# Reordering the setup of a two-layer graph network: needs of a search through TensorE, weight products and adjacency in another order

## The chip, the cores and the metric

One Trainium2 chip, one of its cores. The metric is the device time of one execution in microseconds (us); three runs of the kernel before gave 973.75, 974.02 and 976.36, median 974.02. The engines are named as in the profile: PE is TensorE, PEld its weight loads, DVE is VectorE, ACT is ScalarE, POOL is GpSimd, SP is SyncE. Each runs its own queue of instructions in order, and they wait for each other through semaphores.

## What is computed

`x` is 64 x 128 x 512 (B batches, L features, N = 512 nodes), `adj` is 128 x 128. The first layer is a graph convolution whose adjacency comes from `x` itself:

```python
x_norm = xn / norm(xn)                       # xn: nodes x batches x features
mean_sim = einsum('nbl,mbl->nm', x_norm, x_norm) / B      # 512 x 512
A = mean_sim where among the k = 153 largest of its row (self left out), else 0
deg = A.sum(axis=0);  dinv = where(deg > 0, rsqrt(deg), 0)
An = dinv[:, None] * A * dinv[None, :]
out = einsum('sd,sbl->dbl', An, einsum('nbl,lo->nbo', xn, adj)) + bias
x = layernorm(x + out)
```

The second layer builds two kernels over the 128 rows of each batch from `z_l = h W_lang^T` and `z_g = h W_grav^T` (one of normalised dot products, one of Gaussian distances), mixes them, applies them to `h W_V^T`, and multiplies by `W_O^T`; then a second residual and layernorm. The kernel multiplies `W_lang` and `W_grav` each with itself once ("upper products", as only the blocks from the diagonal on are kept) and `W_V` with `W_O` ("vo product"), so that the loop over batches needs fewer matmuls.

## The kernel before

Every matrix that needs more than 16 bits is held as a high and a low part in float16, and a product of two such matrices is three matmuls (`three`, lines 261 to 266: high times high at L264, high times low at L265, low times high at L266). The high part is a copy on ScalarE, the low part a subtraction on VectorE or GpSimd.

The program has four stages. **Gram matrix:** 16 chunks of `x` are normalised and multiplied, rows 0 and 1 of four row blocks first, then rows 2 and 3. **Setup:** the stage of this change, about 110 to 204 us. **Loop:** 16 groups of four batches; group 0 stands ahead of the loop as `body(0)`. **Tail:** the last group.

In the setup TensorE's queue is written out by hand (L846 to L899). The pieces in it:

- `turn_weight(i, j)` (L640): four float32 matmuls that transpose and scale a piece of weight i (1 is W_grav, 0 is W_lang) into bank 4 or 5. It waits until ScalarE has emptied the piece before last (`wn_out`). ScalarE then takes the high part (`turned_high`, L1050), `less_high` (L650) subtracts it in PSUM by one matmul, and ScalarE takes the rest (`turned_low`, L1054).
- `upper_product(i, d)` (L658): 12 matmuls into bank d (i = 1), after all four pieces are turned. `upper_out` (L1058) scales them out, `upper_high` (L1068) makes the high half `u_h`, and GpSimd's `upper_low` (L426) the low half `u_l`.
- `vo_product(d)` (L628): 12 matmuls of 512 columns into bank d; `vo_out` (L1072) takes the result and its squares. In the kernel before the last, d = 3, waits until the upper product has left its bank, and stands far behind it.
- `degrees(rows)` (L834): column sums of the adjacency A as matmuls with one moving column, in bank 7.
- `mix_nodes(0, b)` (L679): 12 matmuls, the adjacency times one batch of group 0. The first two batches are made k by k, each k after VectorE's `an_l[k]`.
- `first_turn(b)` (L693): four transposes of the normed h of one batch.

VectorE finds the 153 largest of each row by `pick(pair, ...)` (L1321 to L1458), two row blocks at a time: three counts above a guessed cut, then the largest eight of what is still needed (`NEED`), then a loop whose number of rounds comes from the largest need over all 128 partitions. That maximum over partitions is made in two ways: for pair 0 by two transposes on TensorE (L598 to L603) into bank 6, reduced by VectorE from PSUM; for pair 1 by GpSimd's `partition_all_reduce` (L425), read from SBUF:

```python
dve.wait_ge(s["most_ready"], pair + 1)
needs = bank[6][0:1, 0:2 * P] if pair == 0 else most[0:1, :]
dve.tensor_reduce(extra_f[0:1, pair:pair + 1], needs, AX.X, ALU.max).then_inc(ps, 1)
```

After the search `keep` (L1460) writes A, degrees follow, ScalarE takes their root (L1100), VectorE the factors (L1513 to L1524), TensorE transposes them (L871 to L874), and VectorE scales A row by row (L1541); ScalarE copies each row to its high half (L1107), VectorE subtracts for the low half (L1545, L1548). Then VectorE makes some constants and the vo scale (L1552 to L1575), ScalarE adds the bias to each mix (`add_bias`, L1032), GpSimd adds the residual (L435), VectorE takes statistics (L1599), ScalarE the roots and the norm (`first_roots`, `first_norm`), and `first_turn`, the low half of the turned h (L1781) and `body(0)` follow.

Of the kernel before, what the change touches and what calls it, by code (L numbers as in the profile page):

```python
# [25 lines left out]
ALU = mybir.AluOpType  # L26
ACT = mybir.ActivationFunctionType
AX = mybir.AxisListType
ABSMAX = bass.bass_isa.ReduceOp.absmax

P = 128
EXPONENT = 0x7F800000
# [8 lines left out]
def build(nc, x, adj, bias, wlT, wgT, wv, woT, gate, log_sigma, out):  # L41
# [39 lines left out]
    with ExitStack() as ctx:  # L81
        def sb(name, shape, dt=F32):
            return ctx.enter_context(nc.sbuf_tensor(name, shape, dt))
# [58 lines left out]
        guess = sb("guess", [P, 9 + 3 * COUNTS, 2])  # L142
        row_stats = sb("row_stats", [P, 2, 6])
        row_mv = sb("row_mv", [P, 2, 2])
        most = sb("most", [P, 2])
        extra_f = sb("extra_f", [1, 2])
        extra_i = sb("extra_i", [1, 4], I32)
        stats = sb("stats", [P, GB, 6])
# [200 lines left out]
        def _(pool):  # L349
# [53 lines left out]
            def low(dst, raw, hi, pieces, done):  # L403
                n = dst.shape[1]
                for i in range(pieces):
                    mine = slice(i * n // pieces, (i + 1) * n // pieces)
                    last = pool.tensor_tensor(dst[:, mine, :], raw[:, mine, :], hi[:, mine, :], ALU.subtract)  # L407
                last.then_inc(done, 1)
# [12 lines left out]
            for b in range(GB):  # L421
                pool.wait_ge(s["xw_h_ready"], b + 1)
                low(xw_l[:, b, :, :], first_xw[:, b, :, :], xw_h[:, b, :, :], 2, s["xw_l_ready"])
            pool.wait_ge(s["need_ready"], 2)
            pool.partition_all_reduce(most[:], guess[:, 5, :], P, ABSMAX).then_inc(s["most_ready"], 1)  # L425
            def upper_low(n, i):  # L426
                pool.wait_ge(s["w_h_ready"], 3 + n)
                low(u_l[i], u_raw[i], u_h[i], BLOCKS // 2, s["w_l_ready"])

            pool.wait_ge(s["an_l_ready"], KB)  # L430
            upper_low(0, 1)

            def residual(g, slot, b):
                pool.wait_ge(s["mixed"], g * GB + (b + 1))
# [53 lines left out]
        def _(pe):  # L488
# [99 lines left out]
            pe.wait_ge(s["magn_x"], 1)  # L588
            pe.transpose(bank[4][0:8, 0:P], magn[:], ident[:]).then_inc(s["magn_all_ready"], 1)

            for c in range(NC):
                gram(c, range(2, KB), first=(c == 0), last=(c == NC - 1))
                if c == 1:

                    pe.wait_ge(s["magn_root"], 2)
                    pe.matmul(bank[4][:, 0:8], ones[0:8, :], magn_diag[:], start=True,
                              stop=True).then_inc(s["magn_all_ready"], 1)
                if c == 9:  # L598
                    pe.wait_ge(s["need_ready"], 1)
                    pe.wait_ge(s["S_ready"], 5)  # L600
                    for t in range(2):
                        mm = pe.transpose(bank[6][0:1, t * P:(t + 1) * P], guess[:, 5, t:t + 1], ident[:])
                    mm.then_inc(s["most_ready"], 1)  # L603

            def project_x(g, b, xh, xl, to=None):

# [21 lines left out]
            def vo_product(d):  # L628
                pe.wait_ge(s["w_l_ready"], 2)
                wait(pe, s["xw_h_ready"], d)  # L630
                if d == KB - 1:
                    pe.wait_ge(s["u_out"], OUT_OF_ROW[-1])
                for f in range(KB):
                    mm = three(pe, bank[d][:], vo_h[0][:, f, d * P:(d + 1) * P], vo_l[0][:, f, d * P:(d + 1) * P],
                               vo_h[1][:, f, :], vo_l[1][:, f, :], start=(f == 0), stop=(f == KB - 1))
                mm.then_inc(s["vo_ps"], 1)
# [13 lines left out]
            def less_high(i, j):  # L650
                pe.wait_ge(s["wn_h_ready"], (1 - i) * KB + j + 1)
                pe.matmul(bank[4 + j % 2][:], ident_neg, wn_h[i][:, j, :], start=False, stop=True,
                          skip_group_check=True).then_inc(s["wn_rest"], 1)
# [3 lines left out]

            def upper_product(i, d):  # L658
                pe.wait_ge(s["wn_out"], (2 - i) * KB)
                if i and d < KB - 1:  # L660
                    pe.wait_ge(s["vo_out"], d + 1)
                elif i:
                    pe.wait_ge(s["xw_h_ready"], KB)
                elif d == KB - 1:
                    pe.wait_ge(s["vo_steps"], 4)
                for j in range(KB):
                    mm = three(pe, u_bank[i][d][:, 0:NODES - d * P],
                               wn_h[i][:, j, d * P:(d + 1) * P], wn_l[i][:, j, d * P:(d + 1) * P],
                               wn_h[i][:, j, d * P:], wn_l[i][:, j, d * P:], start=(j == 0), stop=(j == KB - 1))
                mm.then_inc(s["m_ps"], 1)  # L670
# [189 lines left out]
            less_high(1, 2)  # L860
            less_high(1, 3)
            vo_product(2)
            for d in range(KB):
                upper_product(1, d)
            turn_weight(0, 0)
            turn_weight(0, 1)
            degrees(range(2, KB))
            less_high(0, 0)
            less_high(0, 1)

            pe.wait_ge(s["dinv_ready"], 1)  # L871
            for k in range(KB):
                mm = pe.transpose(bank[6][:, k * P:(k + 1) * P], dinv_rep[:, k, :], ident[:])
            mm.then_inc(s["dinv_ps"], 1)  # L874
            vo_product(3)

            for k in range(KB):
                for b in range(2):
                    mix_nodes(0, b, range(k, k + 1))
            pe.wait_ge(s["vo_magn_ready"], KB)  # L880
            pe.transpose(bank[7][0:KB, 0:P], vo_magn[:, 0:KB], ident[:]).then_inc(s["vo_turned"], 1)
            turn_weight(0, 2)
            turn_weight(0, 3)
            mix_nodes(0, 2)
            less_high(0, 2)
            less_high(0, 3)
            pe.wait_ge(s["vo_steps"], 3)
            pe.matmul(bank[7][:, 0:KB], ones[0:KB, :], vo_diag[:], start=True, stop=True).then_inc(s["vo_turned"], 1)
            mix_nodes(0, 3)
# [17 lines left out]
        def _(act):  # L907
# [184 lines left out]
            turned_low(1, 3)  # L1092
            vo_out(1)
            vo_out(2)
            for d in range(KB):
                upper_out(1, d)
            turned_high(0, 0)
            turned_high(0, 1)
            act.wait_ge(s["deg_in"], 1)
            act.activation(deg_t[:], deg_m[:], ACT.Sqrt).then_inc(s["deg_root"], 1)  # L1100
            turned_low(0, 0)
            turned_low(0, 1)
            vo_out(3)

            for i in range(KB):
                act.wait_ge(s["an_f"], i + 1)
                act.activation(an_h[:, i, :], A[:, i, :], ACT.Copy).then_inc(s["an_h_ready"], 1)  # L1107
            upper_high(1)

            act.preload_act_table_set("natural_log_exp_and_others")  # L1110

# [101 lines left out]
            act.wait_ge(s["d_ready"], 1)  # L1213
            add_bias(0, 0)
            add_bias(0, 1)
            turned_high(0, 2)
            turned_high(0, 3)
            first_roots(0, 0)
            add_bias(0, 2)
            turned_low(0, 2)  # L1220
            turned_low(0, 3)
            first_norm(0, 0, 0)
            first_norm(0, 0, 1)
            add_bias(0, 3)
# [27 lines left out]
        def _(dve):  # L1252
# [68 lines left out]
            def pick(pair, n, between=lambda: None):  # L1321
# [100 lines left out]
                    n += 2  # L1422

                dve.wait_ge(s["most_ready"], pair + 1)
                needs = bank[6][0:1, 0:2 * P] if pair == 0 else most[0:1, :]
                dve.tensor_reduce(extra_f[0:1, pair:pair + 1], needs, AX.X, ALU.max).then_inc(ps, 1)
                n += 1
                dve.wait_ge(ps, n)
# [111 lines left out]
            for i in range(KB):  # L1540
                dve.scalar_tensor_tensor(A[:, i, :], A[:, i, :], dinv_col[:, i:i + 1], bank[6][:], ALU.mult,  # L1541
                                         ALU.mult).then_inc(s["an_f"], 1)
                if i:
# [9 lines left out]
            dve.wait_ge(cs, 1)  # L1553
            dve.scalar_tensor_tensor(c1(ALPHA_C), c1(ALPHA_C), pw[:, 4:5], pw[:, 5:6], ALU.mult,
                                     ALU.mult).then_inc(s["d_ready"], 1)
            vt = s["vo_steps"]
            dve.wait_ge(s["vo_turned"], 1)
            dve.tensor_reduce(vo_top[:], bank[7][0:KB, 0:P], AX.X, ALU.max).then_inc(vt, 1)
# [290 lines left out]
```

## Time and profile before

| | us |
|---|---|
| median of three runs | 974.02 |
| lowest, highest | 973.75, 976.36 |
| the profiled execution | 975.82 |
| its span, first to last instruction | 974.1 |
| TensorE busy | 927.9 (95%) |
| VectorE busy | 735.7 (76%) |
| ScalarE busy | 525.0 (54%) |
| GpSimd busy | 311.9 (32%) |
| mean granted TensorE clock | 0.988 of full |

The last row is a share: TensorE runs at 2.4 GHz or, when the throttle grants half, at 1.2 GHz. A mean of 0.988 over 974 us is some 23 us at half. Busy shares are averages over stages with different limits; what a stage is bound by is read from its own windows, waits and timeline.

### The profile page before, as it was taken

What the parts mean: (1) busy time and instruction counts of PE and PEld (TensorE: products, weight loads), DVE (VectorE), ACT (ScalarE), POOL (GpSimd) and SP (SyncE); (2) the same over time, 40 slices, a digit from 0 to 9 for tenths busy, and PEclk for the clock granted to TensorE, in tenths of its full rate; (3) what the DMA queues carried; (4) which work ended last, traced back from release to release, by engine and by line L of the source; (5) the groups of instructions that cost most, each with busy time, mean ns of one, the idle gap of its engine ahead of it and who ended that gap; (6) DMA issues with size and microseconds to landing.
All of it is one profiled execution on the core that took longest, in us unless ns stands there. A gap on an engine that the chain in (4) does not pass through costs nothing.

```text
span 974.1 us, 18755 instructions
## 1 busy us (share of the span) xinstructions
PE 927.9 (95%) x6858; PEld 543.4 (56%) x6858; DVE 735.7 (76%) x1650; ACT 525.0 (54%) x911; POOL 311.9 (32%) x396
## 2 busy tenths in 40 slices
PE   3999999899999999999999999999999999999994
PEld 3777786455555555555555546464646464646451
DVE  5787497557787878787877777777777877786866
ACT  6787746575454555555545454545454545453531
POOL 3677372235140404040405050505050505050410
PEclk9999999899999999999999999999999999999997
DMA  6464120010313131222131313131222222121211
GB/s 261 176 212 156 62 88 14 31 44 2 87 52 80 53 78 59 72 63 80 49 92 37 106 27 104 31 98 38 92 43 86 47 82 58 71 43 43 43 44 43
DMA packets 85857, 71.80 MB, mean 74 GB/s; under 512 B 64704, under 2 KB 64832, under 8 KB 83776
## 3 DMA queue, kind: packets, MB, share of 16 engines
q1 hardware_dynamic: 85824, 71.38, 24.5%
q8 instruction: 18, 0.29, 0.1%
q14 instruction: 15, 0.12, 0.0%
HBM read 38.86 MB, written 16.78 MB: 57 GB/s over the span
## 4 chain that ended last, share of the span: by engine, by line
issue 51%; PE 17%; POOL 13%; DVE 12%; ACT 5%; POOLq 1%; DMA 1%; DVEq 0%; ACTq 0%
POOL arena L435 6%; PE bank L527 2%; PE bank L264 2%; POOL arena L440 2%; PE bank L534 2%; PE bank L533 2%; PE bank L265 2%; PE bank L266 2%; ACT arena L1122 2%; POOL arena L474 1%; POOL part_rest L455 1%; DVE stats L1599 1%; ACT arena L1127 1%; PE bank L497 1%; POOL rn_parts L457 1%
## 5 line engine op out<-in xcount | busy, mean ns | idle before, releaser
L264 PE MATMUL bank<-arena 128*128 128x512 f16 (+2 forms) x1056 | 292.9, 302 | 9.1 <-DVE arena L1770 5.9
L265 PE MATMUL bank<-arena 128*128 128x512 f16 (+2 forms) x1056 | 292.2, 301 | 0.0
L266 PE MATMUL bank<-arena 128*128 128x512 f16 (+2 forms) x1056 | 292.1, 301 | 0.0
L264 PE MATMUL pair<-arena 128*128 128x512 f16 (+1 forms) x400 | 152.0, 380 | 0.0
L265 PE MATMUL pair<-arena 128*128 128x512 f16 (+1 forms) x400 | 151.7, 380 | 0.0
L266 PE MATMUL pair<-arena 128*128 128x512 f16 (+1 forms) x400 | 151.4, 379 | 0.0
L264 PEld LDWEIGHTS bank<-arena 128*128 128x128 f16 x1056 | 103.3, 98 | 74.2 <-DVE arena L1770 7.7
L266 PEld LDWEIGHTS bank<-arena 128*128 128x128 f16 x1056 | 103.6, 98 | 63.7 <-issue 1.4
L457 POOL TENSOR_TENSOR sq_parts<-cf,zero 128x4 bf16<-128x4 f32 x16 | 3.3, 208 | 421.7 <-DVE cf L1700 421.7
L265 PEld LDWEIGHTS bank<-arena 128*128 128x128 f16 x1056 | 103.5, 98 | 53.5 <-issue 0.8
L1133 ACT ACTIVATE arena<-bank 128x512 f16<-128x512 f32 x64 | 38.1, 596 | 141.5 <-PE bank L266 141.5
L435 POOL TENSOR_TENSOR arena<-arena 128x512 f32<-128x512 f32 x64 | 81.1, 1267 | 34.2 <-ACT arena L1039 33.9
L1653 DVE SCALAR_TENSOR_TENSOR arena<-bank,arena 128x512 f16<-128x512 f32 x64 | 44.0, 689 | 54.5 <-ACT arena L1133 54.5
L440 POOL TENSOR_TENSOR arena<-arena 128x512 f16<-128x512 f32 x60 | 69.4, 1157 | 44.7 <-ACT arena L1127 42.7
L399 POOL TENSOR_TENSOR arena<-arena 128x2048 f16<-128x2048 f32 x15 | 61.2, 4082 | 19.6 <-ACT arena L930 19.6
L266 PEld LDWEIGHTS pair<-arena 128*128 128x128 f16 x400 | 39.4, 99 | 47.1 <-issue 1.4
L264 PEld LDWEIGHTS pair<-arena 128*128 128x128 f16 x400 | 39.4, 99 | 44.0 <-issue 1.4
L265 PEld LDWEIGHTS pair<-arena 128*128 128x128 f16 x400 | 39.4, 99 | 41.3 <-issue 1.1
L1122 ACT ACTIVATE arena<-arena,ln 128x512 f32<-128x512 f32 x64 | 51.3, 805 | 17.8 <-DVE ln L1625 17.8
L407 POOL TENSOR_TENSOR arena<-arena 128x256 f16<-128x256 f32 x50 | 35.6, 748 | 63.3 <-ACT arena L1070 30.7
L1599 DVE BATCH_NORM_STATS2 stats<-arena 128x6 f32<-128x512 f32 x64 | 44.1, 690 | 9.6 <-POOL arena L435 9.5
L1133 ACT ACTIVATE arena<-pair 128x512 f16<-128x512 f32 x64 | 38.2, 597 | 23.3 <-PE pair L266 21.6
(336 smaller groups left out, 1917.3 us busy)
## 6 DMA issues: line engine op xcount, KB each, us to landing
arena<-in_x SPq DMA_DIRECT2D x33, 1024.0 KB, 5.5
out_dram<-arena SPq DMA_DIRECT2D x15, 1024.0 KB, 4.3
arena<-in_w_grav_t SPq DMA_DIRECT2D x1, 1024.0 KB, 7.3
arena<-in_w_lang_t SPq DMA_DIRECT2D x1, 1024.0 KB, 5.3
arena<-in_w_v SPq DMA_DIRECT2D x1, 1024.0 KB, 8.0
arena<-in_w_o_t SPq DMA_DIRECT2D x1, 1024.0 KB, 7.6
out_dram<-arena SPq DMA_DIRECT2D x4, 256.0 KB, 2.4
arena<-arena SPq DMA_TRANSPOSE x60, 3.2
```

What stands on the lines that cost most here:

```text
L264: pe.matmul(dst, ah, bh, start=start, stop=False)
L265: pe.matmul(dst, ah, bl, start=False, stop=False)
L266: return pe.matmul(dst, al, bh, start=False, stop=stop)
L399: pool.tensor_tensor(xn_l[:, o, :], xc[c % SLOTS], xn_h[:, o, :], ALU.subtract).then_inc(s["xn_l_ready"], 1)
L407: last = pool.tensor_tensor(dst[:, mine, :], raw[:, mine, :], hi[:, mine, :], ALU.subtract)
L435: pool.tensor_tensor(y[:, b, :], y[:, b, :], xg[slot][:, b, :], ALU.add).then_inc(s["y_ready"], 1)
L440: pool.tensor_tensor(h_l[:, b, :], h[slot][:, b, :], h_h[:, b, :], ALU.subtract).then_inc(s["hl_ready"], 1)
L527: mm = pe.matmul(bank[r][:, 0:NODES - r * P], xh[:, mine], xh[:, r * P:], start=begin, stop=(end and r == KB - 1))
L1122: act.activation(h[slot][:, b, :], y[:, b, :], ACT.Identity, scale=ln1[:, 3, b:b + 1], bias=ln1[:, 4, b:b + 1]).then_inc(s["h_ready"], 1)
L1133: act.activation(z_h[i][:, E_ORDER[n], :, :], bank[n][:].rearrange("p (b n) -> p b n", b=GB), ACT.Copy, scale=U_DOWN).then_inc(done, 1)
L1599: dve.bn_stats(stats[:, b, :], y[:, b, :]).then_inc(s["stat1_steps"], 1)
L1653: dve.scalar_tensor_tensor(z_l[i][:, e, :, :], bank[n][:].rearrange("p (b n) -> p b n", b=GB), U_DOWN, z_h[i][:, e, :, :], ALU.mult, ALU.s ...
```

## The change

The maximum need of the second search goes through two TensorE transposes as that of the first, placed behind `vo_product(2)`, and GpSimd's reduction is gone. On TensorE `vo_product(3)` moves ahead of the upper product of W_grav, the degrees ahead of the first two turned pieces of W_lang, and the other two pieces from behind the first mixes to ahead of them. On ScalarE `vo_out(3)` moves ahead of `upper_out`, the root ahead of the turned pieces, `upper_high(1)` ahead of the high halves of the adjacency, and the last two turned pieces between those halves. The low half `u_l[1]` is made by one VectorE instruction behind the adjacency, not by five of GpSimd. `first_roots(0, 0)` stands behind `add_bias(0, 2)`.

```diff
 # GpSimd
-            pool.wait_ge(s["need_ready"], 2)
-            pool.partition_all_reduce(most[:], guess[:, 5, :], P, ABSMAX).then_inc(s["most_ready"], 1)
             def upper_low(n, i):
                 pool.wait_ge(s["w_h_ready"], 3 + n)
+                pool.wait_ge(s["w_l_ready"], 2 + n)
                 low(u_l[i], u_raw[i], u_h[i], BLOCKS // 2, s["w_l_ready"])
-
-            pool.wait_ge(s["an_l_ready"], KB)
-            upper_low(0, 1)
...
 # TensorE
+            def needs_along(pair):
+
+                pe.wait_ge(s["need_ready"], pair + 1)
+                for t in range(2):
+                    mm = pe.transpose(bank[6][0:1, t * P:(t + 1) * P], guess[:, 5, t:t + 1], ident[:])
+                mm.then_inc(s["most_ready"], 1)
...
             def vo_product(d):
                 pe.wait_ge(s["w_l_ready"], 2)
                 wait(pe, s["xw_h_ready"], d)
-                if d == KB - 1:
-                    pe.wait_ge(s["u_out"], OUT_OF_ROW[-1])
...
                 pe.wait_ge(s["wn_out"], (2 - i) * KB)
-                if i and d < KB - 1:
+                if i:
                     pe.wait_ge(s["vo_out"], d + 1)
-                elif i:
-                    pe.wait_ge(s["xw_h_ready"], KB)
...
             vo_product(2)
+            pe.wait_ge(s["xw_h_ready"], KB)
+            needs_along(1)
+            vo_product(3)
             for d in range(KB):
                 upper_product(1, d)
+            degrees(range(2, KB))
             turn_weight(0, 0)
             turn_weight(0, 1)
-            degrees(range(2, KB))
-            less_high(0, 0)
-            less_high(0, 1)
 
             pe.wait_ge(s["dinv_ready"], 1)
             for k in range(KB):
                 mm = pe.transpose(bank[6][:, k * P:(k + 1) * P], dinv_rep[:, k, :], ident[:])
             mm.then_inc(s["dinv_ps"], 1)
-            vo_product(3)
+            less_high(0, 0)
+            less_high(0, 1)
+            turn_weight(0, 2)
+            turn_weight(0, 3)
 
             for k in range(KB):
                 for b in range(2):
                     mix_nodes(0, b, range(k, k + 1))
             pe.wait_ge(s["vo_magn_ready"], KB)
             pe.transpose(bank[7][0:KB, 0:P], vo_magn[:, 0:KB], ident[:]).then_inc(s["vo_turned"], 1)
-            turn_weight(0, 2)
-            turn_weight(0, 3)
-            mix_nodes(0, 2)
             less_high(0, 2)
             less_high(0, 3)
+            mix_nodes(0, 2)
...
 # ScalarE
             vo_out(2)
+            vo_out(3)
             for d in range(KB):
                 upper_out(1, d)
+            act.wait_ge(s["deg_in"], 1)
+            act.activation(deg_t[:], deg_m[:], ACT.Sqrt).then_inc(s["deg_root"], 1)
             turned_high(0, 0)
             turned_high(0, 1)
-            act.wait_ge(s["deg_in"], 1)
-            act.activation(deg_t[:], deg_m[:], ACT.Sqrt).then_inc(s["deg_root"], 1)
+            upper_high(1)
             turned_low(0, 0)
             turned_low(0, 1)
-            vo_out(3)
-
-            for i in range(KB):
+
+            def an_high(i):
                 act.wait_ge(s["an_f"], i + 1)
                 act.activation(an_h[:, i, :], A[:, i, :], ACT.Copy).then_inc(s["an_h_ready"], 1)
-            upper_high(1)
+
+            an_high(0)
+            an_high(1)
+            turned_high(0, 2)
+            an_high(2)
+            turned_high(0, 3)
+            an_high(3)
...
             add_bias(0, 0)
             add_bias(0, 1)
-            turned_high(0, 2)
-            turned_high(0, 3)
-            first_roots(0, 0)
-            add_bias(0, 2)
             turned_low(0, 2)
             turned_low(0, 3)
+            add_bias(0, 2)
+            first_roots(0, 0)
             first_norm(0, 0, 0)
...
 # VectorE
-                needs = bank[6][0:1, 0:2 * P] if pair == 0 else most[0:1, :]
+                needs = bank[6][0:1, 0:2 * P]
...
+            dve.wait_ge(s["w_h_ready"], 3)
+            dve.wait_ge(s["w_l_ready"], 2)
+            dve.tensor_tensor(u_l[1], u_raw[1], u_h[1], ALU.subtract).then_inc(s["w_l_ready"], 1)
+
             vt = s["vo_steps"]
```

## Rows read from the trace of the kernel before

**Rows 1.** Windows by stage: stretch, length, busy us per engine, then granted clock, DMA share, GB/s.

```profile
165.60:167.10 1.50, 0.00 (x0) 0.00 (x0) 1.47 (x5) 0.60 (x1) 0.00 (x0) 1.00 0.00 0
...
168.80:175.60 6.80, 5.72 (x18) 2.56 (x18) 4.52 (x16) 1.29 (x3) 0.00 (x0) 0.50 0.43 154
175.60:179.00 3.40, 1.00 (x5) 0.26 (x3) 0.47 (x1) 2.33 (x5) 0.00 (x0) 1.00 0.00 0
179.00:182.40 3.40, 3.02 (x8) 1.10 (x9) 3.31 (x6) 1.87 (x4) 0.00 (x0) 0.51 0.00 0
...
957.30:964.10 6.80, 5.30 (x12) 1.64 (x12) 3.66 (x6) 0.37 (x1) 0.00 (x0) 0.50 0.00 1
```

**Rows 2.** Chain of waits, 171 to 178 us: start, length, work.

```profile
171.19 1.12 PE bank L873 x4
...
177.98 0.53 ACT arena L1107
```

**Rows 3.** Timeline of VectorE, the searches: start, length, instruction, idle time before it.

```profile
133.08 0.40 DVE L1426 TENSOR_REDUCE extra_f<-bank 1x1 f32<-1x256 f32 x1
...
154.69 0.21 DVE L1396 TENSOR_SCALAR guess<-guess 128x2 f32<-128x2 f32 x1
...
160.97 0.14 DVE L1426 TENSOR_REDUCE extra_f<-most 1x1 f32<-1x2 f32 x1 [1.49 <-POOL most L425]
...
166.39 1.29 DVE L1464 SCALAR_TENSOR_TENSOR arena<-arena 128x512 f32<-128x512 f32 x2
```

**Rows 4.** Timeline of TensorE from the first degrees to the first body.

```profile
148.41 1.84 PE L840 MATMUL bank<-ones,arena 128*128 128x1 f32 x16
...
157.06 0.38 PE L264 MATMUL bank<-arena 128*128 128x512 f16 x1
...
163.59 2.00 PE L646 MATMUL bank<-arena 128*128 128x128 f32 x16
...
167.14 2.09 PE L840 MATMUL bank<-ones,arena 128*128 128x1 f32 x16 [1.55 <-DVE arena L1464]
...
172.09 0.63 PE L264 MATMUL pair<-arena 128*128 128x512 f16 x1
...
179.38 0.58 PE L264 MATMUL bank<-arena 128*128 128x512 f16 x1 [2.78 <-DVE arena L1545]
...
186.06 0.27 PE L881 MATMUL bank<-ident,vo_magn 128*4 128x128 f32 x1
...
196.57 1.04 PE L697 MATMUL bank<-ident,arena 128*128 128x128 f32 x8
...
204.40 0.38 PE L264 MATMUL bank<-arena 128*128 128x512 f16 x1 [0.41 <-issue]
```

**Rows 5.** Timeline of ScalarE: high halves, upper cast, turned remainders, first norm.

```profile
177.89 1.13 ACT L1107 ACTIVATE arena<-arena 128x512 f16<-128x512 f32 x2
...
181.72 1.25 ACT L1070 ACTIVATE arena<-arena 128x1280 f16<-128x1280 f32 x1
...
192.73 1.07 ACT L1056 ACTIVATE arena<-bank 128x512 f16<-128x512 f32 x2
193.68 1.52 ACT L1122 ACTIVATE arena<-arena,ln 128x512 f32<-128x512 f32 x2
```

**Rows 6.** Timeline of VectorE after the search.

```profile
174.17 1.41 DVE L1541 SCALAR_TENSOR_TENSOR arena<-arena,dinv_col,bank 128x512 f32<-128x512 f32 x2
178.53 0.69 DVE L1545 TENSOR_TENSOR arena<-arena 128x512 f16<-128x512 f32 x1 [2.96 <-ACT arena L1107]
...
186.36 0.28 DVE L1558 TENSOR_REDUCE vo_top<-bank 4x1 f32<-4x128 f32 x1 [3.51 <-PE bank L881]
...
189.86 1.28 DVE L1599 BATCH_NORM_STATS2 stats<-arena 128x6 f32<-128x512 f32 x2
...
192.78 0.16 DVE L1625 SCALAR_TENSOR_TENSOR ln<-mv,ln 128x2 f32<-128x2 f32 x1
```

**Rows 7.** Timeline of GpSimd, 183 to 190 us.

```profile
183.13 3.19 POOL L407 TENSOR_TENSOR arena<-arena 128x256 f16<-128x256 f32 x5 [22.19 <-ACT arena L1070]
186.59 2.50 POOL L435 TENSOR_TENSOR arena<-arena 128x512 f32<-128x512 f32 x2 [0.27 <-ACT arena L1039]
```

More of the change, by code:

```diff
@@ L28 @@
 AX = mybir.AxisListType
-ABSMAX = bass.bass_isa.ReduceOp.absmax
 P = 128
@@ L144, in build @@
         row_mv = sb("row_mv", [P, 2, 2])
-        most = sb("most", [P, 2])
         extra_f = sb("extra_f", [1, 2])
@@ L598, in _ @@
                 if c == 9:
-                    pe.wait_ge(s["need_ready"], 1)
                     pe.wait_ge(s["S_ready"], 5)
-                    for t in range(2):
-                        mm = pe.transpose(bank[6][0:1, t * P:(t + 1) * P], guess[:, 5, t:t + 1], ident[:])
-                    mm.then_inc(s["most_ready"], 1)
+                    needs_along(0)
             def project_x(g, b, xh, xl, to=None):
```

## The prediction

> **What bounds the kernel now.** I read the page first: TensorE is busy for nearly the whole span, and the late part of the program repeats one loop that TensorE fills; the change touches nothing in it. So I looked for the slices before the loop where TensorE stands or is slow. The windows by stage [rows 1] show that place: TensorE stands from 165.6 to 167.1 (1.5 us without an instruction), runs at a granted clock of 0.50 (1.2 of 2.4 GHz) from 168.8 to 175.6, is busy for little of 175.6 to 179.0, and is at half clock again to 182.4. The same happens once more in the tail at 957.3. The chain of waits [rows 2] names who holds it: TensorE's transposes of the node factors at 171.19, then a copy of ScalarE at 177.98. The timelines say why.
>
> VectorE runs the second search. It knows its needs at 154.69, but reads their maximum at 160.97 after a wait of 1.49 for GpSimd's reduction; the first search took the same maximum out of PSUM with no wait [rows 3]. It hands over its first new row from 166.39. TensorE by then has done the upper product (from 157.06) and two turned pieces (163.59, 2.00 us), and stands 1.55 until the degrees start at 167.14 [rows 4]. ScalarE can make the high halves of the adjacency only from 177.89, since the last weight product (from 172.09, at half clock) stands before them in its queue, as `vo_out(3)` [rows 4, 5]. VectorE has the scaled row at 174.17 and its remainder at 178.53 [rows 6]. So the mix starts at 179.38, 2.78 late, and ends at 186.06 [rows 4]; from there VectorE's vo scale, the statistics, the norms, the transposes of h and the first body at 204.40 follow one another.
>
> **The change part by part,** on the clock of the profiled execution.
>
> *Search, product, degrees.* The needs now go through two TensorE transposes, behind `vo_product(2)`. TensorE gets there at 157.06, after the needs are known (154.69), so it doesn't wait, and the maximum is in PSUM before VectorE wants it at 160.97 - 1.49 = 159.48. The wait of 1.49 goes; the reduction reads 256 values from PSUM (0.40) and not 2 from SBUF (0.14), so the search ends about 1.2 to 1.3 earlier, and its rows come at about 165.8. Two transposes cost some 0.2. The upper product takes 163.59 - 157.06 = 6.53 for 12 matmuls each of 512, 384, 256 and 128 columns, so one of 512 columns takes 0.218 at full clock. Then `vo_product(3)`, 12 of these: 2.6. It had to wait for the upper product's banks and no longer does. TensorE is free for the degrees at 157.06 + 0.2 + 2.6 + 6.53 = 166.4, later than the rows at 165.8. So of the 1.2 won in the search only 167.14 - 166.4 = 0.74 arrives: TensorE is late next. At full clock and without standing, the degrees take 1.84 as at 148.41 and not 2.09: their sum comes **1.0** earlier [rows 3, 4].
>
> A rule speaks against this step. The Trainium skill, GPSIMD Engine Reference, "When to use GPSIMD", lists the cross-partition reduce among what only GpSimd can do; by it the wait would stay and the gain would be about 0.7 less. The first search's read from PSUM [rows 3] decides for the transposes.
>
> *Roots and factors.* Two turned pieces (2.0) now lie between the degrees and the four factor transposes; they fill TensorE while ScalarE takes the root and VectorE makes the factors, 1.96 us in the trace (from 167.14 + 2.09 to the transposes at 171.19), so they are covered: both end at about 170.2. The transposes then run at full clock: eight of h take 1.04, so four take some 0.6, where they took 1.12 at half. The scaled row comes 1.0 + **0.5** earlier, at 172.7 and not 174.17 [rows 2, 4, 6].
>
> *High halves.* ScalarE's `vo_out(3)` is now long done at 161.5. Before the first high half stand two turned copies, the cast `upper_high(1)` (1.25) and two remainders (1.1); these end at 172.9, the scaled row at 173.45, so the row decides. VectorE's first remainder starts at 173.45 + 0.6 + 0.1 = 174.15 in place of 178.53, **4.4** earlier. The other two turned pieces now stand on TensorE ahead of the mix, and wait for the remainders at 172.4 and 172.9; they end at 174.3, before the mix may start at 179.38 - 4.4 = 175.0. They thus leave the mix, where 1.8 of them lay after 186.06. ScalarE's two copies for them lie between high halves 2, 3 and 4, which come every 1.3 and have room for 0.6 more [rows 4 to 6].
>
> *Mix.* 24 matmuls of 0.218 are 5.2, where half clock made them 6.7: **1.5** more. The mix ends at 180.2, 5.9 earlier [rows 4]. VectorE is free for the vo scale only after the subtraction that it takes over from GpSimd. The trace has no 128x1280 subtraction on VectorE: 2.5 times the 0.69 of a 128x512 one is 1.7, and GpSimd's 3.19 is the other end. I take 1.7, by the row of the same engine. It starts at 178.5, and ends at 180.2, when the wait for 180.45 was due anyway: nothing, with no cover to spare. On GpSimd it ended just ahead of the first residual at 186.59 [rows 6, 7]; it has to leave that queue, else it would hold residuals that now start at 180.7.
>
> *Norms.* The statistics at 189.86 move with the mix to 184.0. Their factors were ready at 192.94, but the norm started at 193.68, behind two turned remainders [rows 5, 6]. These now run before. **0.6 to 0.7** more. The rest, norms, transposes of h, their low halves, the first body, hangs on this chain: the body at 204.40 - 6.5 = 197.9.
>
> **Sum:** 1.0 + 0.5 + 2.9 (the high halves no longer behind the product) + 1.5 + 0.65 = **6.5**. The 1.8 of the turned pieces isn't added: it lies on TensorE, and the chain through the statistics is later there, so TensorE will stand some 2.4 before the third transpose of h (191.7 to 194.1 of the new time). With it the most that the stretch can give is about 7.7. The profiled execution took 975.82 (span 974.1), 1.8 above the median of 974.02. 975.82 - 6.5 = 969.3, and of the median **967.5**.
>
> **Rivals.**
> *A, the clock falls in the new gaps.* The change opens two: about 1.4 us at 171.1, while TensorE waits for a turned remainder, and 2.4 at 191.7. For: in this trace the clock fell behind 1.5 us of standing followed by thin degrees, and behind 2.4 of standing [rows 1]. Against: in the new order dense work lies close around each gap. A half-clock mix gives back the 1.5 and a half-clock last product and body 1.0 to 1.7. With one of them the gain is about 5.1, time **968.9**; with both 3.5, 970.5. Chance 0.28. The Trainium skill, TensorE: Matmul & The Clock Gate, "What's actually happening", says that the monitor behind the clock runs freely and does not start with the kernel; by that rule the same program may fall into either case, and the trace, being one execution, cannot show it.
>
> *B, VectorE becomes the bound.* If the moved subtraction takes GpSimd's 3.19, it ends 1.2 after the vo maximum is due, and the statistics, which have 0.8 over the residual, come 1.2 later: gain 5.3, **968.7**. For it: no slack ahead. Against: VectorE's rows are quick. Chance 0.1.
>
> *C, the change doesn't do what it says:* `needs_along` is late and VectorE waits as before, for TensorE. TensorE is there 2.4 ahead of VectorE, and a delay only counts beyond the 0.6 by which TensorE is late itself. If all of the 1.49 stayed, the gain would be 5.5 to 5.8, 968.4. Chance 0.05.
>
> *D, slower.* TensorE stays at half clock from the 171.1 gap through the mixes and products that follow, because the two turned pieces that lay between the mixes, and kept it busy there, are gone. Each us of dense work at half clock loses 0.5. It decides from 13 us on (no gain); slower by 0.3% needs 19. Three of the longest half-clock stretch [rows 1] in a row, 20.4 us, lose 10.2: 974.0 - 6.5 + 10.2 = **977.7**. Against it: after 3 to 7 us of matmuls each half-clock stretch of this trace ended. Chance 0.03.
>
> **How the numbers follow.** Forecast 0.54, A 0.28, B 0.1, C 0.05, D 0.03. Low end: the 7.7 that TensorE could give and another us that the tail's half clock may take or leave, 965.2. High end: both gaps cold and some of B, a gain of 2.8, 971.2. A measurement can tell about 0.3% (2.9 us) from no change: faster means under 971.1. All of the forecast, B and C and most of A lie there: 0.91; 0.06 same; 0.03 slower.
>
> **What would show it.** Degrees at 166.4 with no idle time before them; transposes of the factors near 170.2 at a clock of 1.0; mix from 175.0, 24 matmuls in 5.2; statistics at 184.0; the first body at 197.9, and from there the same 770 us to the end. Wrong it would be if TensorE waits at the turned pieces past 175, if ScalarE's first high half comes after 174.5, if the windows show 0.50 from 172 on, or if the body starts later than 201.

## The result and the profile after

Eight runs of each kernel gave 969.06 us (968.91 to 971.95) for the changed kernel and 975.71 (973.75 to 977.37) for the kernel before, whose eight include the three that the forecast knew: a ratio of 0.9951, 95% interval 0.9933 to 0.9969. The change makes it faster, by 0.5%. The forecast was 967.5 with a range of 965.2 to 971.2. The profiled execution of the changed kernel took 968.98, its span is 967.2, so 6.9 shorter than that of before.

All times of the setup below are counted from the moment when VectorE knows the needs of the second search, since the stage ahead of it, which the change leaves alone, took 0.53 less in this execution: 154.69 in [rows 3], 154.16 here. The timeline of VectorE after:

```profile
154.16 0.21 DVE L1397 TENSOR_SCALAR guess<-guess 128x2 f32<-128x2 f32 x1
...
158.86 0.40 DVE L1427 TENSOR_REDUCE extra_f<-bank 1x1 f32<-1x256 f32 x1
...
172.23 1.40 DVE L1542 SCALAR_TENSOR_TENSOR arena<-arena,dinv_col,bank 128x512 f32<-128x512 f32 x2
173.67 0.69 DVE L1546 TENSOR_TENSOR arena<-arena 128x512 f16<-128x512 f32 x1
...
177.91 1.49 DVE L1559 TENSOR_TENSOR arena<-arena 128x1280 f16<-128x1280 f32 x1
180.00 0.28 DVE L1563 TENSOR_REDUCE vo_top<-bank 4x1 f32<-4x128 f32 x1 [0.60 <-PE bank L879]
...
183.49 1.27 DVE L1604 BATCH_NORM_STATS2 stats<-arena 128x6 f32<-128x512 f32 x2
...
190.18 0.69 DVE L1604 BATCH_NORM_STATS2 stats<-arena 128x6 f32<-128x512 f32 x1 [2.88 <-POOL arena L429]
...
195.95 1.28 DVE L1786 TENSOR_TENSOR arena<-pair,arena 128x512 f16<-128x512 f32 x2
```

The reduction from PSUM has no idle time before it where [rows 3] had 1.49. The remainder at 173.67 follows the scaled row directly, where [rows 6] had 2.96 of waiting for ScalarE. The moved subtraction (1.49) is over 0.60 before VectorE goes on: it is covered. The timeline of TensorE after:

```profile
156.53 0.38 PE L589 MATMUL bank<-ident,guess 128*1 128x128 f32 x2
...
165.86 1.90 PE L834 MATMUL bank<-ones,arena 128*128 128x1 f32 x16
167.62 2.03 PE L642 MATMUL bank<-arena 128*128 128x128 f32 x16
169.71 0.66 PE L868 MATMUL bank<-ident,rinv_rep 128*128 128x128 f32 x4
170.20 0.59 PE L648 MATMUL bank<-arena 128*128 128x512 f16 x2
172.07 2.02 PE L642 MATMUL bank<-arena 128*128 128x128 f32 x16 [1.28 <-ACT arena L1052]
174.51 0.38 PE L262 MATMUL bank<-arena 128*128 128x512 f16 x1 [0.42 <-DVE arena L1546]
...
179.69 0.27 PE L879 MATMUL bank<-ident,vo_magn 128*4 128x128 f32 x1
...
193.58 1.36 PE L691 MATMUL pair<-ident,arena 128*128 128x128 f32 x8 [2.18 <-ACT arena L1125]
...
198.41 0.38 PE L262 MATMUL bank<-arena 128*128 128x512 f16 x1
```

From 156.5 to 170.8 TensorE hardly stands; the mix runs from 174.51 to 179.69, 5.2 for its 24 matmuls where [rows 4] had 6.7. Before the third transpose of h it stands 2.18. The windows by stage (busy us per engine, then the granted clock, DMA share, GB/s) show what that gap does:

```profile
165.60:168.40 2.80, 2.80 (x31) 2.80 (x29) 0.64 (x4) 0.71 (x4) 0.00 (x0) 1.00 0.32 118
...
172.20:175.60 3.40, 2.98 (x22) 2.21 (x22) 3.33 (x6) 2.51 (x6) 0.00 (x0) 1.00 0.00 0
...
191.00:195.00 4.00, 1.77 (x13) 1.11 (x12) 1.29 (x8) 3.24 (x8) 0.00 (x0) 0.99 0.73 262
195.00:198.00 3.00, 3.00 (x20) 2.36 (x18) 2.64 (x8) 2.06 (x7) 0.00 (x0) 0.50 0.00 0
```

The two half-clock stretches of [rows 1] ahead of the body are gone, and a new one lies behind the new gap, at 195 to 198. The last low half of h is done at 195.95 + 1.28 = 197.23, but the last upper product, at half clock, ends only as the body starts at 198.41.

The same marks in both executions, from the known need on:

| mark | before | after | earlier by | forecast |
|---|---|---|---|---|
| degrees' sum at VectorE | 14.58 | 13.63 | 0.95 | 1.0 |
| first scaled row | 19.48 | 18.07 | 1.41 | 1.5 |
| mix starts | 24.69 | 20.35 | 4.34 | 4.4 |
| mix ends | 31.37 | 25.53 | 5.84 | 5.9 |
| statistics | 35.17 | 29.33 | 5.84 | 5.9 |
| last low half of h done | 49.61 | 43.07 | 6.54 | 6.5 |
| first body | 49.71 | 44.25 | 5.46 | 6.5 |

The span is 6.9 shorter: 0.53 ahead of the stage, 5.46 in it, and 0.91 in the 770 us behind it, where TensorE's last matmuls run partly at half clock in either kernel, for 6.8 us before [rows 1] and for 3.4 after.

### The profile page after: what moved, and what is told of

It is laid out like the page before. It is cut to its first block, busy times and chain, and to the rows that moved or that the text cites. A ratio compares the mean times of both kernels' runs of the same rounds, so it can differ in the third digit from the quotient of the medians.

```text
span 967.2 us, 18752 instructions
## 1 busy us (share of the span) xinstructions
PE 923.8 (96%) x6860; PEld 542.9 (56%) x6860; DVE 736.9 (76%) x1651; ACT 525.3 (54%) x911; POOL 308.6 (32%) x390
## 4 chain that ended last, share of the span: by engine, by line
issue 51%; PE 18%; POOL 13%; DVE 11%; ACT 5%; POOLq 1%; DMA 0%; DVEq 0%; ACTq 0%
POOL arena L429 6%; PE bank L521 2%; PE bank L262 2%; POOL arena L434 2%; PE bank L264 2%; PE bank L263 2%; PE bank L527 2%; PE bank L528 2%; POOL arena L468 2%; ACT arena L1125 1%; POOL part_rest L449 1%; ACT arena L1130 1%; DVE stats L1604 1%; PE bank L491 1%; POOL rn_parts L451 1%
## 5 line engine op out<-in xcount | busy, mean ns | idle before, releaser
L1035 ACT ACTIVATE arena<-bank,bias_c,col 128x512 f32<-128x512 f32 x32 | 25.0, 784 | 44.3 <-PE bank L264 44.3
```

Of the source, the lines that this page charges most:

```text
L1035: act.activation(y[:, b, :], bank[b][:], ACT.Identity, scale=c1(ALPHA_C), bias=bias_c[:]).then_inc(s["mixed"], 1)
```

## The experiments

The forecast's marks are borne out up to the last low half of h, but two questions are open: how much of the 5.46 is the order and how much the clock, and what the new gap costs. "Unread" matmuls below write a bank that nobody reads before it is overwritten; they only keep TensorE busy, and `fill(n, ...)` is n of them, of 512 columns each. Ratios are to the kernel before, run beside the edits on the same chip: its median was 973.65 beside e1 to e4 and 973.60 beside e5 to e8 on one chip, and 973.22 beside e9 to e12 on another, over 28, 24 and 20 runs.

Bodies are counted from the known need, each in one profiled execution. Executions of the same order at the same clock agree within 0.02 (44.25 and 44.27 for the changed kernel, 43.16 and 43.16 for e2 and e12).

**e1, the changed kernel again.** No edit.

> The changed kernel as it is, a second time, so that the others can be set against it on the same chip. If the place where the clock falls belongs to the program, the profile again shows 0.50 from about 195 to 198.3 and the first body at 198.4. If it belongs to the execution, the half-clock stretch lies elsewhere or is missing, and the body starts between 197.2 (hT ready) and 198.5. Time 969, some runs up to 972.

Measured: 969.49 (968.56 to 972.24, 11 runs), ratio 0.9962 (0.9946 to 0.9978). The windows again have half clock behind the gap:

```profile
191.00:194.00 3.00, 0.82 (x6) 0.42 (x4) 0.91 (x7) 2.37 (x6) 0.00 (x0) 1.00 0.81 279
194.00:198.00 4.00, 3.95 (x24) 3.05 (x24) 2.90 (x8) 2.82 (x9) 0.00 (x0) 0.57 0.14 53
```

The need is known at 154.02 and the body starts at 198.29: 44.27, as the first time. In both executions the clock falls there; the start of the fall differs by some tenths.

**e2, the gap filled.**

```diff
             upper_product(0, 1)
+            fill(9, bank[6], wn_h[0][:, 0, 0:P], wn_h[0][:, 0, :])
             first_turn(2)
```

> Nine matmuls whose result nobody reads stand in the gap of 2.2 us ahead of the third transpose of h; the output is unchanged. If half clock behind that gap delays the first body, the clock stays at 1.00, the last upper product takes 2.0 and not 3.6, the body starts at 197.3 and not 198.4, and the time is 1.1 below the changed kernel. If the low halves of hT hold the body anyway, the body and the time stay within 0.2.

Measured: 968.28 (966.99 to 968.54, 6 runs), ratio 0.9939 (0.9918 to 0.9960); 1.2 under e1's median. The windows, then the first scaled row, the start of the mix and the first body:

```profile
191.00:194.00 3.00, 2.77 (x15) 1.19 (x14) 1.24 (x8) 1.93 (x6) 0.00 (x0) 1.00 0.74 242
194.00:198.00 4.00, 3.54 (x34) 2.84 (x35) 2.89 (x8) 3.95 (x11) 0.00 (x0) 1.00 0.21 80
```

```profile
172.55 1.41 DVE L1547 SCALAR_TENSOR_TENSOR arena<-arena,dinv_col,bank 128x512 f32<-128x512 f32 x2
...
174.83 0.38 PE L262 MATMUL bank<-arena 128*128 128x512 f16 x1 [0.42 <-DVE arena L1551]
...
197.63 0.38 PE L262 MATMUL bank<-arena 128*128 128x512 f16 x1 [0.41 <-issue]
```

The need is known at 154.47, so the body comes at 43.16, 1.09 earlier than without the fill, right behind the last low half of h (43.07). So the new gap cost 1.09 through the clock.

**e3, the kernel before with its gaps filled.**

```diff
+            fill(6, bank[6], wn_h[1][:, 0, 0:P], wn_h[1][:, 0, :])
             degrees(range(2, KB))
             less_high(0, 0)
             less_high(0, 1)
+            fill(4, bank[6], wn_h[1][:, 0, 0:P], wn_h[1][:, 0, :])
...
             vo_product(3)
+            pe.wait_ge(s["wn_out"], KB + 1)
+            fill(12, bank[4], wn_h[1][:, 0, 0:P], wn_h[1][:, 0, :])
```

> The kernel before, with 22 matmuls whose result nobody reads in its three gaps (6 ahead of the degrees, 4 ahead of the factor transposes, 12 ahead of the mix); the output is unchanged. It tells the share of the clock from the share of the order. By my sum: the last weight product takes 2.6 and not 4.3, the mix 5.2 and not 6.7, the search's wait and the product ahead of the high halves stay: mix from 177.4, body near 201, about 3.4 below the kernel before. If the clock is nearly all of the gain: 6 below. If the order is all of it: within 0.5 of before.

Measured: 970.96 (970.35 to 971.90, 12 runs), ratio 0.9965 (0.9951 to 0.9980). The clock is 1.00 through the setup. The scaled row, ScalarE's first high half, the mix and the body:

```profile
172.51 1.41 DVE L1549 SCALAR_TENSOR_TENSOR arena<-arena,dinv_col,bank 128x512 f32<-128x512 f32 x2
...
174.53 1.13 ACT L1115 ACTIVATE arena<-arena 128x512 f16<-128x512 f32 x2
...
176.01 0.38 PE L264 MATMUL bank<-arena 128*128 128x512 f16 x1 [0.19 <-DVE arena L1553]
...
199.42 0.38 PE L264 MATMUL bank<-arena 128*128 128x512 f16 x1 [0.41 <-issue]
```

The need is known at 153.75 and the body starts at 199.42: 45.67, where the kernel before had 49.71. The half-clock stretches of that execution thus cost 4.04; I had expected 3.4. By the medians they cost 2.7, as the profiled execution is one of the longer ones. Nothing of the order was changed. The kernel before, in the 28 runs beside these, went from 970.64 to 978.11; with its gaps filled it stays within 1.6 at the low end of that.

**e4, the search's part alone, in the old order.** GpSimd's reduction goes, `needs_along(1)` stands behind `vo_product(2)`, all else is as before.

> The kernel before with the search's part alone: the maximum need of the second search goes through TensorE, all else in the old order. By my sum the degrees start 1.2 to 1.3 earlier, as TensorE is free at 165.8 in the old order, so the body comes 1.2 to 1.3 earlier where the clock falls as before, and up to 4.5 earlier where the shorter standing keeps it at full. If the search isn't on the path: within 0.3 of before.

Measured: 970.47 (968.85 to 975.92, 12 runs), ratio 0.9978 (0.9958 to 0.9997). The times again lie wide, and by the clock: the seven runs from 968.85 to 970.60 have a mean granted clock of 0.993 or 0.994, the five from 971.69 to 975.92 one of 0.988 to 0.991. In the profiled execution the clock happened to stay at 1.00, although TensorE stood for the whole of

```profile
172.00:174.50 2.50, 0.01 (x1) 0.00 (x0) 1.25 (x3) 2.36 (x5) 0.00 (x0) 1.00 0.00 0
```

and the body came at 44.43 (153.73 to 198.16), as early as the changed kernel's 44.25, and 5.28 before that of the kernel before, where I had expected at most 4.5. So a standing of 2.8 may leave the clock alone and one of 2.2 may not.

**e5, e4 with its gaps filled.** 6 unread matmuls ahead of the factor transposes and 11 ahead of the mix.

> The old order with the search's part alone, and 17 matmuls whose result nobody reads in its two gaps (6 ahead of the factor transposes, 11 ahead of the mix); the output is unchanged. It asks whether the order is worth anything once the clock can't fall. If the gain is the search and the clock: the wide spread of the search's part alone (968.9 to 975.9) closes to about 969 to 970, and the first body comes 1.2 to 1.3 after that of the changed kernel with its gap filled. If the order itself holds 2.9 of the gain, as my sum had it: 971 or more.

Measured: 969.21 (968.11 to 969.80, 8 runs), ratio 0.9959 (0.9943 to 0.9975). The spread closed. The scaled row, the mix and the body:

```profile
171.41 1.41 DVE L1555 SCALAR_TENSOR_TENSOR arena<-arena,dinv_col,bank 128x512 f32<-128x512 f32 x2
...
174.91 0.38 PE L264 MATMUL bank<-arena 128*128 128x512 f16 x1 [0.40 <-DVE arena L1559]
...
198.30 0.38 PE L264 MATMUL bank<-arena 128*128 128x512 f16 x1 [0.41 <-issue]
```

The body comes at 44.45 (153.85 to 198.30): 1.22 before e3, which is the search, and 1.29 behind e2, which is the order. At full clock the order holds 1.3, not 2.9.

**e6, GpSimd's reduction back in e2.**

> The changed kernel with its gap filled, and GpSimd's reduction back for the second search. By my sum VectorE waits 1.4 to 1.5 again, its rows come 1.2 to 1.3 later, but TensorE needed 0.6 to 0.7 of that for itself and loses the two transposes (0.2): the degrees start 0.7 later, and so does the body; +0.7 to the filled kernel. If the whole wait lies on the path: +1.3. If the search is hidden: 0.

Measured: 968.16 (967.07 to 972.52, 7 runs), ratio 0.9945 (0.9927 to 0.9963). The profile is of the longest of these, 972.52: TensorE stood 0.79 ahead of the degrees, and the clock was 0.50 from about 168.8 to 175.6, so its body (46.17) doesn't answer the question. The rows came 1.3 later and the degrees 0.72 later.

**e7, the last weight product late in e2.**

```diff
             needs_along(1)
-            vo_product(3)
...
             less_high(0, 0)
             less_high(0, 1)
+            vo_product(3)
             turn_weight(0, 2)
```

The product's waits for its bank return, and on ScalarE `vo_out(3)` and `upper_high(1)` go back too, as the cast overwrites the product's operand; the changed kernel could move the cast only because it moved the product.

> The changed kernel with its gap filled, and the last weight product back behind the degrees, on TensorE and on ScalarE (the cast of the upper product has to go back behind it too, since it overwrites the product's operand). All at full clock. By my sum, in which this product ahead of the high halves costs 2.9: +2.9. If 1.7 of the 2.9 was half clock: the mix starts 1.2 to 1.6 later, the degrees 2.6 earlier on TensorE but with the rows later than that, so the factors 0.6 earlier: +0.6 to +1.2.

Measured: 971.07 (970.34 to 972.64, 12 runs), ratio 0.9973 (0.9959 to 0.9986). The profile fell into half clock from about 166 to 173, with TensorE standing 1.86 ahead of the degrees. 2.8 over e2, and the body at 47.65; but order and clock are mixed again, so e9 takes them apart.

**e8, the roots first in e2.** `first_roots(0, 0)` ahead of `add_bias(0, 2)`, and both ahead of the turned remainders, on ScalarE.

> The changed kernel with its gap filled, and the first roots ahead of the third bias and the two turned remainders on ScalarE, as before. The norm of the first batch then starts behind a bias of 0.76 and two remainders of 1.08, of which 0.82 lies in ScalarE's idle time: +1.0 to the filled kernel (my sum had 0.65). If the norm isn't on the path: 0.

Measured: 968.54 (967.69 to 971.86, 11 runs), ratio 0.9951 (0.9936 to 0.9965). By time it can't be told from e2. In the profile the body comes at 43.89 (154.26 to 198.15), 0.73 after e2. That is near my term of 0.65; the 1.0 of the expectation was too much.

**e9, e7 with the stands filled** (8 unread matmuls ahead of the degrees, 5 ahead of the mix).

> The changed kernel with its gap filled and the last weight product late, once more, now with 8 unread matmuls where TensorE then stands ahead of the degrees and 5 ahead of the mix, so that the clock can't fall there. What is left is the place of the product in the queues. By the first sum (2.9 for it): first body at 46.0 after the need is known, against 43.16 in the filled kernel, and 971. If most of the 2.9 was half clock: body at 44.1 to 44.5, time 0.9 to 1.3 above the filled kernel.

Measured: 969.32 (967.65 to 971.09, 12 runs), ratio 0.9956 (0.9939 to 0.9973). The body comes at 44.58 (153.57 to 198.15): the place of the product, with the cast, is worth 1.42. Of these, 1.12 are there at the start of the mix (21.48 against 20.36); the other 0.30 is one small VectorE instruction behind it, the scale's 4x4 one, which took 1.32 here and 1.02 in e2. ScalarE takes the product's result right ahead of the first high half:

```profile
172.31 0.60 ACT L1081 ACTIVATE arena<-pair 128x512 f32<-128x512 f32 x1 [1.72 <-PE pair L264]
172.94 0.63 ACT L1083 ACTIVATE arena<-arena 128x512 f32<-128x512 f32 x1
...
173.56 1.13 ACT L1114 ACTIVATE arena<-arena 128x512 f16<-128x512 f32 x2
```

The runs of e9 lie in two groups, 967.7 to 968.6 and 970.1 to 971.1. The profiled one (968.02) is of the first. Five of the six runs of the second group have a mean clock of 0.991 or 0.992 and not 0.993 or 0.994, so in them the clock fell somewhere; where, and why the sixth (970.58 at 0.994) is long, stays open.

**e10, e6 with 4 unread matmuls ahead of the degrees.**

> The changed kernel with its gap filled and GpSimd's reduction back, with 4 unread matmuls where TensorE then stands ahead of the degrees. By the first sum, with the clock at full: degrees 0.7 later, first body 0.7 later (43.9 after the need is known), time 0.7 above the filled kernel. If the search also counts in full: 44.4.

Measured: 968.34 (967.74 to 970.22, 7 runs), ratio 0.9957 (0.9940 to 0.9975). The degrees are 0.82 and the body 0.88 later than in e2 (44.04, from 154.05 to 198.09), with the clock at full: of the 1.2 to 1.4 that the search gains, 0.9 arrives in the new order, and 1.22 in the old one (e3 against e5). The median doesn't show the 0.9.

**e11, the moved subtraction back on GpSimd, early.**

```diff
+            upper_low(0, 1)
+
             def residual(g, slot, b):
...
-            dve.wait_ge(s["w_h_ready"], 3)
-            dve.wait_ge(s["w_l_ready"], 2)
-            dve.tensor_tensor(u_l[1], u_raw[1], u_h[1], ALU.subtract).then_inc(s["w_l_ready"], 1)
```

> The changed kernel with its gap filled, and the low half of the upper product back on GpSimd, as soon as its high half is there and not behind the adjacency. VectorE is then free 1.5 earlier, while the wait for the vo maximum, 0.6 behind it, stays. By my sum (the subtraction is covered): the statistics and the body within 0.1 of the filled kernel. If VectorE is the bound (rival B): up to 1 earlier. If the two engines hinder each other while VectorE scales the adjacency: up to 1 later.

Measured: 968.76 (967.84 to 969.77, 8 runs), ratio 0.9951 (0.9933 to 0.9970). The body comes at 44.04 (154.22 to 198.26), 0.88 later than in e2. GpSimd subtracts for 3.18 from 171.58; in the same time VectorE's steps are long:

```profile
171.58 3.18 POOL L405 TENSOR_TENSOR arena<-arena 128x256 f16<-128x256 f32 x5 [17.18 <-ACT arena L1073]
```

```profile
171.76 0.51 DVE L1544 TENSOR_SCALAR dinv_col<-dinv,col 128x4 f32<-128x4 f32 x1
172.31 0.59 DVE L1546 TENSOR_SCALAR dinv_col<-dinv_col,col 128x4 f32<-128x4 f32 x1
172.94 1.41 DVE L1549 SCALAR_TENSOR_TENSOR arena<-arena,dinv_col,bank 128x512 f32<-128x512 f32 x2
174.38 0.93 DVE L1553 TENSOR_TENSOR arena<-arena 128x512 f16<-128x512 f32 x1
```

The two small ones take 0.23 each in e9, which has nothing on GpSimd there, and the subtraction 0.69 [rows 6]. What the three take longer, 0.28, 0.36 and 0.24, is the whole 0.88. The third outcome of the expectation: the engines hinder each other. The Trainium skill, SBUF — State Buffer, "Who interferes with whom", tells of a port pair that VectorE and GpSimd share as an exclusive lock, and that a VectorE instruction with two SBUF inputs contends with a GpSimd instruction that reads SBUF; the long 0.93 agrees with it.

**e12, all gaps filled, the last group's too.**

```diff
+                if not has_next:
+                    pe.wait_ge(s["e_ready"], g + 1)
+                    fill(14, bank[5], w3_h[:, 0, 0:P], w3_h[:, 0, :])
                 pe.wait_ge(s["k_ready"], g + 1)
...
+                else:
+                    fill(5, bank[5], w3_h[:, 0, 0:P], w3_h[:, 0, :])
                 pe.wait_ge(s["kT_l_ready"], g + 1)
...
+            fill(4, bank[7], wn_h[1][:, 0, 0:P], wn_h[1][:, 0, :])
             turn_weight(0, 2)
             turn_weight(0, 3)
```

(and the 9 of e2.)

> The changed kernel with its gaps filled: 9 unread matmuls ahead of the third transpose of h, 4 ahead of the third turned piece, and 14 and 5 in the last group, where TensorE waits for VectorE and the clock fell in every profile so far; the output is unchanged. The last group at full clock should end 1.0 to 1.3 earlier: 967.0 to 967.3 with little spread, and a clock of 1.00 to the last matmul. If VectorE alone sets the last group's pace: 968.3 as the filled kernel.

Measured: 965.41 (965.04 to 965.76, 6 runs), ratio 0.9923 (0.9904 to 0.9942): faster than both kernels, with less spread than any other, and by more than I expected. The last matmuls run at full clock:

```profile
948.00:952.00 4.00, 3.52 (x20) 1.69 (x18) 3.00 (x6) 0.60 (x1) 0.00 (x0) 1.00 0.00 0
952.00:956.00 4.00, 1.42 (x7) 0.46 (x5) 4.00 (x7) 0.00 (x0) 0.00 (x0) 1.00 0.01 2
```

From the body to the end it takes 766.8 (963.6 - 196.81), where the changed kernel took 768.8 and e2 769.1: 2.0 to 2.3 less, where I had expected 1.0 to 1.3. A further 0.8 of the difference to e2 lies ahead of the known need (153.65 against 154.47), where no edit reaches. The body comes at 43.16 as in e2; the 4 in the other gap gave nothing, as the clock didn't fall there in e2 either.

## Why the prediction held, and where it was wrong

**The account of the 5.46.** Between the two profiled executions stand three bodies at full clock, each less the next: the half-clock stretches of the execution before cost 4.04 (49.71 to e3's 45.67); the search gives 1.22 (e3 to e5); the order gives 1.29 (e5 to e2's 43.16); the new gap takes 1.09 back (e2 to 44.25). 4.04 + 1.22 + 1.29 - 1.09 = 5.46. The 4.04 holds for that execution only. By the medians the clock gives 2.7, the search 1.75 and the order 0.9, and the gap takes 1.2: 4.2 in all (973.65 to e1's 969.49).

**Search, product, degrees: right.** Forecast 1.0, measured 0.95. That TensorE is late next was right too: degrees start at 11.70 after the need in the new order and at 11.14 with the search's part alone (e5). Two transposes cost 0.22, VectorE's reduction from PSUM took 0.40, and the wait of 1.49 was gone. The Trainium skill, GPSIMD Engine Reference, "When to use GPSIMD", lists a cross-partition reduce as GpSimd's alone; for two values over 128 partitions the measurement says otherwise, and it decides.

**Roots and factors, mix: right in size.** 1.41 at the scaled row against 1.5, mix 5.18 against 5.2. Both gains are the clock's, as forecast: e3, in the old order, has them too (4.44 from the degrees' sum to the scaled row where the kernel before had 4.90, and a mix of 5.18).

**High halves: the step that failed.** The marks are right (4.34 against 4.4), and the high halves did stand behind the product, but the size of that is wrong. "2.9 (the high halves no longer behind the product)" took the length of the product in [rows 4], which ran at half clock, as if it belonged to the order. From the first scaled row to the mix it is 5.21 before, 3.50 in e3 and in e5, and 2.28 in e2: of 2.93, 1.71 is the clock and 1.22 the order. The sum came out because the clock stayed at full there in the changed kernel, and for 1.71 of it that is luck: the step gave the queue as the cause.

The whole order is worth only 1.29, since it also takes something back. The degrees now stand behind the product, and their sum comes 0.52 later in e2 than in e5 (13.64 against 13.12 from the known need). The high halves give 1.22. From the end of the mix to the statistics e2 takes 0.39 more (3.81 against 3.42): VectorE's small instructions there run beside another instruction of GpSimd than in e5, and the 4x4 one takes 1.02 and not 0.34; why was not tested. The statistics and norms behind them give 0.97. So the 1.42 of e9 and the 0.73 of e8, each one part taken out of the new order, don't add up to it.

**Norms: right.** 0.6 to 0.7 forecast; the step from the statistics to the last low half of h shrank by 0.70 (6.54 - 5.84), and e8 gives 0.73.

**VectorE (B): not so.** The subtraction took 1.49 and ended 0.60 ahead of the next need for VectorE. **C** did not come: VectorE's wait for the maximum is gone. **D** did not come: in the changed kernel's two profiles the only half-clock stretch ahead of the body lasted 3.4. Of the four signs of being wrong, only that of the clock came, and late: 0.50 from 195 on and not at the mix.

**Rival A: half of it came.** The prediction named the gap of 2.4 at 191.7 and priced it at 1.0 to 1.7; it was 2.18 at 191.4 and cost 1.09. The other gap, 1.28 at 170.8, did no harm in either profile. So what came is this rival's case of one cold gap (gain 5.1, 968.9) and not the forecast's 6.5, and its chance of 0.28 looks too low: the profiles of the changed kernel and of e1 both have the fall. That one program can fall into either case is seen in the kernel before and in e4, whose times spread over 7 us, and in the gap of 2.8 that the clock survived in one execution of e4 and not in that of the kernel before. The Trainium skill, TensorE: Matmul & The Clock Gate, "What's actually happening", says that the monitor behind the clock does not start with the kernel; these runs agree with it.

**The median.** 967.5 was the sum on the median of three runs, 974.02. With 1.09 given back it would have been 968.6; 969.06 and 969.49 were measured. The 6.5 was read from an execution 1.8 longer than that median, with a mean granted clock of 0.988 where the median of the 72 runs beside the experiments is 0.991, and should not have been taken off the median whole. The profiled execution was forecast at 969.3 and took 968.98, but only with 0.53 and 0.91 from outside the stage: that it came so close is luck.

## What to carry to other kernels

A matmul's duration in a trace is that of its clock at that moment (0.63 and 0.38 for the same 512 columns in [rows 4]). Before a stretch's time is credited to the order of a queue, divide it into what it would be at full clock and the rest; here 4.04 of 5.46 was clock in the profiled execution, and 2.7 of 4.2 by the medians. Where TensorE, on the critical path, stands a microsecond or two in front of dense work, matmuls put into the gap, even such as nobody reads, can be worth more than moving dependencies (4.04 against 1.29 here), and they also narrow the spread of the times. Where the clock doesn't fall, as in the second gap of e12, they give nothing.

## What the runs showed of the hardware that was not expected

The spread of the kernel before (970.6 to 978.1 over 28 runs of one program on one core) goes with its gaps: filled, it is 970.4 to 971.9. It also follows the mean granted clock: among the 72 runs of it beside the experiments the spans are 968.9 to 972.2 at 0.992, 970.0 to 971.6 at 0.991, 973.1 to 974.1 at 0.988 and 974.8 to 975.5 at 0.986. A standing of 2.8 passed without a fall in one execution (e4), while 2.2 led to one in two others, and 0.8 followed by the thin degrees in one of e6; that the place depends on the execution is what these runs show, the rule behind it is not. And a subtraction on GpSimd stretched two VectorE instructions of 4 elements per partition from 0.23 to 0.51 and 0.59 (e11).
